# Cross-attention block: first half of the keys projected before the second half of the context is turned, first sweeps spread, a later key projection behind the first scores

## The edit

TensorE's program projects the first half of the first pair's keys right after the queries, ahead of turning the second half of the context. Sweeps 0 and 1 come before the second half of the keys; the other six go two by two ahead of the first three value projections. The second pair's queries are projected after the maxima's rows instead of before, and the first half of the second pair's keys after the first two chunks of scores. ScalarE and VectorE follow the same order, the banks are dealt out anew, and the second pair's weights are loaded ahead of the bias row and the output weights.

```diff
--- before.py
+++ after.py
@@ -77,10 +77,10 @@
 def uses_in_order():
 
     order = [(("turn", 0, g), (g % 3,)) for g in range(QT)]
-    order += [(("q", 0), (1,)), (("turn", 0, 4), (2,)), (("turn", 0, 5), (0,))]
-    order += [(("k", 0, 0), HEADS), (("k", 0, 1), (2,))]
-    order += [(("v", 0, j), (j % 2,)) for j in range(QT)]
-    order += [(("q", 1), (2,)), (("max", 0), (0,)), (("k", 1, 0), HEADS)]
+    order += [(("q", 0), (1,)), (("k", 0, 0), HEADS), (("turn", 0, 4), (2,)), (("turn", 0, 5), (0,))]
+    order += [(("k", 0, 1), (1,))]
+    order += [(("v", 0, j), (2 * (j + 1) % 3,)) for j in range(QT)]
+    order += [(("max", 0), (0,)), (("q", 1), (1,)), (("k", 1, 0), HEADS)]
     for n in range(PHASES):
         def swept(place, r, banks, n=n):
             return [(("sweep", s), banks) for s in SWEEP_PLAN[n, place, r]]
@@ -310,11 +310,12 @@
             load_wqk(0)
             load_ctx(0, 1)
             load_wv(0)
+            eng.wait_ge(wqk_split, 1)
+            load_wqk(1)
             row(fcb_row, fc_b).then_inc(fcb_in, 16)
             load_wo(0)
-            for n in range(1, 3):
-                eng.wait_ge(wqk_split, n)
-                load_wqk(n)
+            eng.wait_ge(wqk_split, 2)
+            load_wqk(2)
             load_x(1)
             load_ctx(1, 0)
             load_ctx(1, 1)
@@ -651,17 +652,19 @@
             for g in range(QT):
                 turn(0, g)
             project_q(0)
+            project_k(0, 0)
             turn(0, 4)
             turn(0, 5)
-            project_k(0, 0)
+            sweep(0)
+            sweep(1)
             project_k(0, 1)
-            for j in range(QT):
-                sweep(2 * j)
-                sweep(2 * j + 1)
+            for j in range(QT - 1):
+                sweep(2 * j + 2)
+                sweep(2 * j + 3)
                 project_v(0, j)
+            project_v(0, QT - 1)
+            max_rows(0)
             project_q(1)
-            max_rows(0)
-            project_k(1, 0)
 
             def run(n, r):
                 c = KT * n + 2 * r
@@ -669,6 +672,8 @@
                     sweep(s)
                 scores(c)
                 scores(c + 1)
+                if c == 0:
+                    project_k(1, 0)
                 for s in SWEEP_PLAN[n, "right", r]:
                     sweep(s)
 
@@ -801,14 +806,13 @@
             for g in range(QT):
                 turn_hi(0, g)
             q_hi(0)
+            k_hi(0, 0)
             turn_hi(0, 4)
             turn_hi(0, 5)
-            k_hi(0, 0)
             k_hi(0, 1)
             for j in range(QT):
                 keep_v(0, j)
             q_hi(1)
-            k_hi(1, 0)
             for n in range(PHASES):
                 c = KT * n
                 exps(c)
@@ -818,6 +822,7 @@
                 if n == LAST:
                     keep_denominators(n - 1)
                 if n == 0:
+                    k_hi(1, 0)
                     k_hi(1, 1)
                 if prepares(n):
                     q_hi(n + 2)
@@ -1023,14 +1028,18 @@
                 nc.vector.scalar_tensor_tensor(y[:, t, :], y[:, t, :], rstd[:, t:t + 1], b_row[:, :],
                                                ALU.mult, ALU.add).then_inc(ln_done, 1)
 
-            for g in range(TURNS):
+            for g in range(QT):
                 turn_lo(0, g)
             q_lo(0)
-            k_lo(0, 0)
+            turn_lo(0, 4)
+            turn_lo(0, 5)
             pieces(0)
             pieces(1)
+            k_lo(0, 0)
+            pieces(2)
+            pieces(3)
             k_lo(0, 1)
-            for s in range(2, FIRST):
+            for s in range(QT, FIRST):
                 pieces(s)
             join_max(0)
             turn_max(0)
```

## The computation

```python
def _L0_xattn_ref(q, k, v, W_qs, W_ks, W_vs, fc_w, fc_b, ln_g, ln_b):
    N_HEAD, M_DIM, K_DIM, V_DIM = (16, 256, 64, 64)
    B, Lq, _ = q.shape
    residual = q
    qh = (q @ W_qs).reshape(B, Lq, N_HEAD, K_DIM)
    kh = (k @ W_ks).reshape(B, k.shape[1], N_HEAD, K_DIM)
    vh = (v @ W_vs).reshape(B, v.shape[1], N_HEAD, V_DIM)
    temperature = np.power(K_DIM, 0.5).astype(np.float32)
    attn = jnp.einsum('bqhd,bkhd->bhqk', qh, kh) / temperature
    attn = jax.nn.softmax(attn, axis=-1)
    out = jnp.einsum('bhqk,bkhd->bqhd', attn, vh).reshape(B, Lq, N_HEAD * V_DIM)
    out = out @ fc_w + fc_b
    x = out + residual
    mu = jnp.mean(x, axis=-1, keepdims=True)
    var = jnp.mean(jnp.square(x - mu), axis=-1, keepdims=True)
    return (x - mu) * jax.lax.rsqrt(var + LN_EPS) * ln_g + ln_b
# called with q = x (2, 512, 256) and k = v = ctx (2, 1024, 256)
```

## The kernel as it stood

| what | value |
|---|---|
| time, median of three | 459.59 us |
| profiled execution: time, span | 459.73 us, 457.9 us |
| TensorE busy | 430.7 us, 94% of the span |
| GpSimd busy | 369.6 us, 81% |
| ScalarE, VectorE busy | 311.5 us (68%), 276.3 us (60%) |
| chain that ended last, by engine | TensorE 70%, GpSimd 12%, VectorE 6%, ScalarE 5% |
| start of the first queries' projection on TensorE | 9.43 us |
| start of the first scores on TensorE | 30.14 us (their banks are begun there) |
| start of scores, chunk 2 | 40.58 us in the chain of waits |

### Its profile

One profiled execution on the slowest core, in us unless ns is written; L12 is line 12 of the kernel. 1 busy time (PEld: TensorE's weight loads), 2 busy tenths in 40 slices (PEclk: granted clock), 3 DMA queues, 4 the chain that ended last, 5 costly groups with the idle time before them and its releaser, 6 DMA issues.

```text
span 457.9 us, 7023 instructions
## 1 busy us (share of the span) xinstructions
PE 430.7 (94%) x2542; PEld 267.1 (58%) x2542; DVE 276.3 (60%) x399; ACT 311.5 (68%) x388; POOL 369.6 (81%) x248
## 2 busy tenths in 40 slices
PE   5999999999999999999999999999999999897793
PEld 4675666566565766656565756566465656543353
DVE  2667566565566655565566655575866856542376
ACT  3346686876869677777879776876867687775330
POOL 4608867999889889898889889898979977889544
PEclk9999999999999999999999999999999999989898
DMA  6620203020120203011120203010120101000011
GB/s 226 184 80 16 72 1 106 2 76 7 41 65 3 81 1 106 1 48 35 40 67 4 81 1 105 1 64 20 44 62 1 60 1 59 1 10 2 1 57 48
DMA packets 19374, 21.54 MB, mean 47 GB/s; under 512 B 3340, under 2 KB 16524, under 8 KB 19340
## 3 DMA queue, kind: packets, MB, share of 16 engines
q1 hardware_dynamic: 19052, 20.04, 13.9%
q10 hardware_dynamic: 288, 1.05, 0.8%
HBM read 19.79 MB, written 1.29 MB: 46 GB/s over the span
## 4 chain that ended last, share of the span: by engine, by line
PE 70%; POOL 12%; DVE 6%; ACT 5%; issue 4%; DMA 1%; POOLq 0%; SPq 0%; ACTq 0%; DVEq 0%
PE heads L602 18%; PE st L587 15%; PE aux L530 9%; PE aux L505 8%; POOL ksum L393 8%; PE aux L550 7%; PE aux L646 4%; PE heads L505 4%; PE aux L611 3%; ACT st L795 2%; ACT probs L785 1%; DVE piece L903 1%; DVE y L1010 1%; DMA wqk_raw<-in_L_xattn_W_ks 1%; DVE ksum L983 1%
## 5 line engine op out<-in xcount | busy, mean ns | idle before, releaser
L393 POOL TENSOR_TENSOR ksum<-ksum,probs 128x1024 f32<-128x1024 f32 x90 | 214.8, 2387 | 38.8 <-ACT probs L785 31.8
L785 ACT ACTIVATE probs<-st 128x1024 f32<-128x1024 f32 x128 | 124.5, 1024 | 70.4 <-PE st L587 67.3
L910 DVE TENSOR_REDUCE piece<-aux 128x1 f32<-128x512 f32 x114 | 74.5, 685 | 78.3 <-PE aux L550 78.3
L795 ACT ACTIVATE st<-seed 128x1024 f32<-128x1024 f32 x118 | 118.0, 1033 | 1.2 <-DMA seed<-maxima 1.2
L602 PE MATMUL heads<-probs,v 128*64 128x512 f32 x512 | 118.3, 602 | 0.3
L903 DVE TENSOR_REDUCE piece<-aux 128x2 f32<-128x1024 f32 x63 | 77.1, 1224 | 19.7 <-PE aux L550 19.4
L602 PEld LDWEIGHTS heads<-probs,v 128*64 128x64 f32 x512 | 34.4, 137 | 66.0 <-issue 49.5
L550 PE MATMUL aux<-k_hi,q_hi 64*128 64x512 f32 x240 | 54.4, 445 | 5.7 <-DVE piece L903 2.1
L587 PE MATMUL st<-q_hi,k_hi 64*128 64x512 f32 x256 | 52.7, 402 | 1.6 <-ACT st L795 1.5
L587 PE MATMUL st<-q_hi,k_lo 64*128 64x512 f32 x256 | 51.7, 393 | 0.0
L587 PE MATMUL st<-q_lo,k_hi 64*128 64x512 f32 x256 | 51.4, 392 | 0.0
(11 more groups left out here) (120 smaller groups left out, 634.6 us busy)
## 6 DMA issues: line engine op xcount, KB each, us to landing
seed<-maxima SPq DMA_DIRECT2D x15, 512.0 KB, 3.6
wqk_raw<-in_L_xattn_W_qs SPq DMA_DIRECT2D x16, 128.0 KB, 2.8
wqk_raw<-in_L_xattn_W_ks SPq DMA_DIRECT2D x16, 128.0 KB, 2.7
wv_raw<-in_L_xattn_W_vs SPq DMA_DIRECT2D x8, 256.0 KB, 4.0
wo_raw<-in_L_xattn_fc_w SPq DMA_DIRECT2D x16, 128.0 KB, 2.1
ctx_raw<-in_ctx SPq DMA_DIRECT2D x3, 512.0 KB, 6.9
y<-in_x ACTq DMA_DIRECT2D x1, 512.0 KB, 3.8
ctx_raw<-in_ctx ACTq DMA_DIRECT2D x1, 512.0 KB, 5.9
```

The lines of the kernel that those rows point to most:

```text
L393: eng.tensor_tensor(ksum[n % 2][:, :, :], left[:, :, :], probs[c % 4][:, :, :], ALU.add).then_inc(ksum_done, 1)
L785: nc.scalar.activation(probs[c % 4][:, :, :], st[c % 2][:, :].rearrange("p (h q) -> p h q", h=2), ACT.Exp).then_inc(exp_done, 1)
L795: nc.scalar.activation(st[c % 2][:, :].rearrange("p (h q) -> p h q", h=2), seed[n % 2][:, :, :], ACT.Copy).then_inc(seeded, 1)
L910: nc.vector.tensor_reduce(piece[n % 2][:, half, head:head + 1, qt], sweep_bank(s, head), AX.X, ALU.max, negate=True).then_inc(piece_done, 1)
```

## Timing with the edit

The kernel needs nearly the same time, 0.41% more.

The changed kernel took 460.85 us (median of 12 executions, 459.82 to 461.7), the kernel before 459.35 us (median of 12 on the same chip, 457.47 to 459.77). The ratio is 1.0041, with a 95% interval of 1.0028 to 1.0054: slower by about 1.9 us (1.3 to 2.5); the two medians taken alone differ by 1.50 us. The profiled execution of after took 459.99 us, which is near the low end of its kernel; that of before took 459.73 us, which is near the high end of its own. The two traces therefore differ by 0.3 us only, and they have to be read past a difference in TensorE's pace that has nothing to do with the change. That difference comes first.

The account below looks back on a forecast made before the run. TensorE was taken as the bound, its matmuls filling 94% of the span. Terms of 0.9 + 0.4 + 0.6, less 0.1 for the maxima, gave +1.8 us on 459.59, about 461.3; predicted 461.2 us, range 459.2 to 463.0.

Parts of the forecast that it names:

- The frame: Whole kernel: TensorE bounds it, matmuls fill 94% of the span, and the change takes no matmul away.
- Only what TensorE idles can be won, 1.4 us at most: Front: TensorE idles 0.2, 0.6 and 2.1 us in waits; some 1.4 us is within reach.
- The second half of the keys would start after a wait of 1.1 us in place of 0.2: First pair's keys: ScalarE splits the first half before the turned context, so the second starts near 16.4 instead of 15.22.
- The maxima would start 1 us earlier but pay for a key split: VectorE's chain of eight maxima: begins about 1 us earlier, pays 0.68 us for a split; first scores near 30.1, as before.
- the sum's terms: Loss ahead of chunk 2's scores: 0.9 + 0.4 + 0.6, less 0.1 for the maxima, +1.8 us.
- the 0.4 us for sweeps: First pair's sweeps, two banks deep, wait on the maxima about 1 us in all against 0.6.
- The sweep behind the moved keys would wait 0.6 us for their split: Sweep after the second pair's first keys: their split follows two exponentials on ScalarE, 0.6 us more of waiting.
- Nothing gives the delay back: Behind chunk 2's scores, which start about 1.8 us later, TensorE is filled, so the delay stays.
- The strongest way to the other side: Front: maxima end 1.5 us earlier, moved projections fill every gap, about 458.2 us; faster by over 0.5% given 0.08.

Follow-up runs that it names:

- the kernel before with its turns at full pace: Kernel before with 30 extra 128x128 matmuls of ones on TensorE ahead of the first turn; 460.12 us, ratio 1.002.
- the back part of the change: Kernel before with only the second pair's queries moved behind the maxima's rows and its first keys behind two chunks of scores; 462.07 us, ratio 1.006.

## Looking back

### Why the prediction held, and where its sum was off

The forecast was 461.2 us, some 1.6 us above the 459.59 us it started from; 460.85 us was measured, and by the ratio that is 0.41% above the kernel before (interval 0.28 to 0.54%), about 1.9 us. The frame held: TensorE is the bound, no matmul was saved, and in the front one wait of TensorE grew and another is new. The main cause is that work of TensorE was moved out of the places where it covered a way through ScalarE and VectorE. The largest part is the first half of the second pair's keys, moved behind the first two chunks of scores. The next sweep needs their split on ScalarE and now stands directly behind the projection: TensorE waited 0.69 us there, where the scores had covered the split before. Undoing that move alone took 1.18 us out of the 29.93 us from the first queries to the scores of chunk 2 (with 0.70 us of slower matmuls in that execution taken off). Filling the gap ahead of the second half of the first pair's keys with the first values took out 0.46 us, since a wait of 0.73 us for the maxima came in place of the 0.96 us; both together took out 1.60 us and brought the kernel to 458.84 us, beside 459.17 us of the kernel before in the same rounds (ratio 1.0004, interval 0.9986 to 1.0022). A rest may be left: the traces then show 28.33 us, against 27.87 in the kernel before with its turns at full pace. By time alone neither single edit could be told from the full change; their shares rest on the traces.

Point by point:

- Only what TensorE idles can be won, 1.4 us at most. Nothing speaks against it: no matmul was removed, and the kernel got no faster.
- The second half of the keys would start after a wait of 1.1 us in place of 0.2, because ScalarE splits the first keys before the turned context. The size is right, 0.96 us in place of 0.17; the reason is not what the traces show. The split holds the context up by less than 0.1 us: the first turn ends near 12.8 us, and ScalarE begins on it at 12.86. The way from the turns to the second half of the keys takes 2.66 us, and as long in the kernel before when its turns run at full pace. The wait grew because only two sweeps were left to fill that time, where a key projection had filled it.
- The maxima would start 1 us earlier but pay for a key split, so the first scores would start as before, with sweeps waiting 1 us instead of 0.6. This step failed in its size. The sweeps waited 0.50 us against 0.55, the first maxima started 1.33 us earlier (3.74 us behind the first queries against 5.07), and the scores started 0.86 us earlier (16.92 us behind them against 17.78). Of the sum's terms, the 0.4 us for sweeps was not there.
- The sweep behind the moved keys would wait 0.6 us for their split, which follows two exponentials on ScalarE. The size is right, 0.69 us; the order on ScalarE is not the reason. The exponentials were over 0.55 us before the projection ended, and the wait is the split's own 0.60 us with its hand-over.
- Missing from the sum: the moved projection took 1.60 instead of 1.38 us and the sweep behind it 0.49 instead of 0.23, together 0.48 us. The projection's part goes with the change from scores, which use 64 rows of the array, to projections, which use 128. The sweep's part is the change back or the start after a wait; the runs do not part the two. The 0.48 us is about as large as the term that was not there, and that the two nearly cancel was luck: 0.79 more for the turned context, 0.69 for the split and 0.48 for the two lengthened lines make 1.96 us, beside a measured 1.9 (1.3 to 2.5).
- Nothing gives the delay back. Right: both traces need 417.32 us from the scores of chunk 2 to the end, and no other trace of this case less than 417.2.

The strongest way to the other side, maxima ready 1.5 us earlier, nearly came about: they were widened 14.68 us behind the first queries (25.63 less 10.95) instead of 15.87 (28.23 less 12.36), 1.19 us earlier. It did not lower the time, because chunk 2 does not wait for chunk 0 but for the projections and sweeps that stand between and for the steps of ScalarE and VectorE among them. The last 8.2 us of that are the same in both traces. What the earlier maxima did pay for is the new order: with the back part of the change put into the kernel before, without the front part, TensorE waited 1.3 us for the maxima and the kernel took 462.07 us.

### What to carry to other kernels

Where one engine is full, starting a milestone earlier need not be worth anything by itself (the first scores began 0.86 us earlier here, and the kernel got slower): write down the list of work up to the next point that every order shares, and count waits on that list. A product that must pass through another engine before its next use (here a split on ScalarE) needs other work of the first engine between the product and that use, about as long as the way through the other engine. With the first scores put back there, and with the first values put into the other gap, the waits of 0.69 and 0.96 us went. Count changes between matmul forms as well: putting one projection between scores and a sweep lengthened the two by 0.48 us beside the wait, 0.22 of it on the projection itself.

### What the runs showed of the hardware

TensorE's pace in the front differs from one execution to the next. The same six matmuls of 512 columns took 2.93 us in the trace of before, 1.66 us in that of after, and 2.35 us in the run that projects the first values ahead of the second half of the first pair's keys. From start to start that is some 0.43 us for a matmul at the slow pace and 0.23 us at the fast one, a ratio near that of TensorE's two levels, 1.2 and 2.4 GHz. The granted clock does not show it. Windows of the kernel before over those matmuls (busy time and count of each engine, then granted clock, DMA share, GB/s):

```profile
9.43:12.00 2.57, 2.57 (x6) 2.05 (x7) 0.87 (x2) 0.31 (x1) 2.49 (x3) 1.00 0.35 104
```

And of the changed kernel:

```profile
9.30:11.00 1.70, 1.70 (x7) 1.42 (x8) 0.75 (x2) 0.01 (x1) 1.62 (x3) 1.00 0.30 88
```

The column before the DMA share reads 1.00 in both, at half and at full pace. The Trainium skill, "TensorE: Matmul & The Clock Gate", Part 1, says that the number of slow matmuls at the start of one kernel varies from run to run; the traces agree: the changed kernel and the one with the second pair's keys put back have the same program up to there and took 1.66 and 2.93 us. By the same part of that page of the Trainium skill, earlier work on TensorE should bring the full pace earlier; the kernel before with 30 extra matmuls, busy on TensorE from 1.31 us on, was still slow at 11.2 us, so this case does not show it. The times of the kernel before fall into two groups some 1.5 us apart, and the six profiled executions without extra matmuls fit that the slow front is the reason: those with 1.65 and 1.66 us for the first queries were among the two fastest of their kernel, those with 2.93 us were in the upper half of theirs. That was seen, not isolated by an experiment. It means that a difference of 1 to 2 us between two single traces says little here until the first queries' time is taken out.
